# Attention scores as three 64-row products on the halves of the array, with negated scores, a chained minimum and wider exponentials

## The chip, the cores and the metric

The kernel runs on one core of a Trainium2 chip. The metric is device time in microseconds (us), the median of the executions shown. The core's engines work side by side and meet at semaphores: TensorE (PE; its weight loads are PEld), VectorE (DVE), ScalarE (ACT), GpSimd (POOL) and SyncE (SP), which issues most of the transfers.

## The reference

One transformer block over 2304 tokens (a 48 x 48 grid) of 768 channels, 12 heads of 64 channels, all in fp32. Cut to the part that the change touches:

```python
q, k, v = (qkv[0], qkv[1], qkv[2])                    # 12 heads, 2304 tokens, 64 channels
attn = jnp.einsum('bqc,bkc->bqk', q * scale, k)
attn = (attn.reshape(B * nh, H, W, H, W) + rel_h[:, :, :, :, None] + rel_w[:, :, :, None, :]).reshape(...)
attn = jax.nn.softmax(attn, axis=-1)
out = jnp.einsum('bqk,bkc->bqc', attn, v)
```

Before it stand a layer norm and the product for q, k and v; behind it the output projection, a second layer norm and a two-layer MLP with GELU.

## The kernel before

The kernel has four phases, one after the other: `phase_qkv` (norm, q, k, v and the products with the relative position tables, all written to DRAM), `phase_attention`, `phase_proj` and `phase_mlp`. The change lies in the attention phase and in what feeds it.

To reach fp32 accuracy with one-pass products (type fp32r), q, k, v and the probabilities are split into a high and a low part. A tile of queries holds the 64 high rows of q on partitions 0 to 63 and the 64 low rows on 64 to 127; the keys stand twice, on both halves of the partitions, the high part and the low part side by side along the columns. One product over all 128 rows is thus (high q + low q) times one part of k, and two products that accumulate give all four terms.

The phase works through 72 groups (12 heads, 6 groups of 384 queries), each of nine steps `s`. In step `s` of group `g` a tile of 128 queries (`qt = s // 3`) meets a chunk of 768 keys (`c = s % 3`):

- PE (L762): four score products of 384 columns (two halves `j` of the chunk, each with two parts of k; L787) into one of two `score_ps` buffers; then six fp32 transposes of 128 x 128 (L799) of probabilities that are eleven steps old, for two tiles of 128 keys; then four products of transposed probabilities with the values (L812), twelve steps old. Once in a group (`s == 4`) three small fold products (L780) stand ahead of the scores and put the finished output back with the queries on the partitions.
- DVE (L830): one instruction (L836) adds the bias to 768 columns of scores, writes them to `probs` and takes the row maximum of the chunk into `max`; then the low parts of two transposed tiles (`pT_lo`, L846). After each third step a small reduction (L850) makes the negated maximum of the three chunks. Once in a group it scales and writes the output (L857 to L867).
- ACT (L879): two copies of transposed probabilities to the high part (`pT_hi`, L886), then an exponential over 768 columns with its row sum (L898), three steps behind the scores. Its bias is the negated maximum, so it waits for `maxed`.
- POOL (L741): the bias of the next chunks, two additions per step (L753), in three buffers.
- SP (L671): loads queries (L578, two transfers per group) and position terms one group ahead, keys (L687) and values one head ahead.

The order on each engine is the order of the code. The steps of groups 4 to 71 run in a loop (L651) over two groups; with two groups per pass, the slot in which the keys of a head lie has an address that is only known at run time, and each score product is preceded by an instruction that works it out (ISA in the order of PE below).

Of the kernel before, what the change touches and what calls it, by code (L numbers as in the profile page):

```python
# [14 lines left out]
P = 128  # L15
GRID = 48
TOK = GRID * GRID
C = 768
NH = 12
# [10 lines left out]
LOWEST = -3.0e38  # L30
# [59 lines left out]
def phase_qkv(nc, io, con, scr, front):  # L90
# [11 lines left out]
    with ExitStack() as ctx:  # L102
# [78 lines left out]
        with nc.Block() as block:  # L181
# [220 lines left out]
            def _(act):  # L402
# [4 lines left out]
                def read_out(u, ch, oc):  # L407
# [84 lines left out]
            def _(v):  # L492
# [42 lines left out]
                def constants():  # L535
# [4 lines left out]
                    v.tensor_scalar(con["q_bias"][:, :], con["qk_b"][:, 0:KC], SCALE, None, ALU.mult).then_inc(bias_done, 1)  # L540
# [33 lines left out]
def load_queries(sp, scr, front, gi, h):  # L574

    p = gi % 2
    for part in range(2):
        sp.dma_start(front["queries"][p][part * HD:(part + 1) * HD, :].bitcast(F32),  # L578
                     scr["qk"][0, part, ds(h * HD, HD), gi * CH:(gi + 1) * CH]).then_inc(front["q_in"][p], 16)
# [16 lines left out]
def load_first_keys(sp, scr, front, i):  # L596

    dup, part = i // 2, i % 2
    sp.dma_start(front["keys"][dup * HD:(dup + 1) * HD, part * TOK:(part + 1) * TOK].bitcast(F32),
                 scr["qk"][1, part, 0:HD, :]).then_inc(front["k_first"], 16)  # L600


def phase_attention(nc, io, con, scr, front, nxt):
# [9 lines left out]
    with ExitStack() as ctx:  # L613
# [7 lines left out]
        mx = [n_.sb(f"max{i}", [P, 3]) for i in range(6)]  # L621
        nmax = [n_.sb(f"negmax{i}", [P, 1]) for i in range(6)]
        sums = [n_.sb(f"sums{i}", [P, 3, 3]) for i in range(2)]
# [13 lines left out]
        maxed, exped = n_.sem("at_maxed"), n_.sem("at_exped")  # L637
# [5 lines left out]
        def groups(eng, step):  # L643
# [10 lines left out]
            for g in range(GROUPS, GROUPS + 2):  # L654
                group(g, g % 2)

# [11 lines left out]
        with nc.Block() as block:  # L668

            @block.sync  # L670
            def _(sp):  # L671
# [9 lines left out]
                def load_keys(h):  # L681
                    wait(sp, scored, 9 * NCH * (h - 1))
                    passed(sp, sp_passed)
                    slot = (h % 2) * 2 * TOK
                    for dup in range(2):
                        for part in range(2):
                            sp.dma_start(keys[dup * HD:(dup + 1) * HD, ds(slot + part * TOK, TOK)].bitcast(F32),  # L687
                                         scr["qk"][1, part, ds(h * HD, HD), :]).then_inc(k_in, 16)
# [16 lines left out]
                def head(h, more=True):  # L705
                    for gi in range(NCH):
# [10 lines left out]
                        if gi == 1 and more:  # L717
                            load_keys(h + 1)
# [5 lines left out]
                head(0)  # L724
                with sp.Fori(1, NH - 1) as h:
                    head(h)
                head(NH - 1, more=False)
# [33 lines left out]
            def _(pe):  # L761
                def step(g, p, s):  # L762
                    n, qt, c = 9 * g + s, s // 3, s % 3
                    bank = score_ps[(p + s) % 2]
                    if s == 0 and not none(g):
                        pe.wait_ge(q_in[p], 32 * (g // 2) + 32)
# [728 lines left out]
```

## Time and profile before

| | us |
|---|---|
| median of 3 executions | 2934.86 |
| lowest, highest | 2930.48, 2936.13 |
| span of the profiled execution | 2933.5 |
| PE busy in it | 2851.2 |
| DVE busy | 1957.9 |
| ACT busy | 1566.9 |
| POOL busy | 1235.5 |

The span is the time from the first to the last instruction of the profiled execution, and the only time of its own that is shown of that execution; it lies within the range of the three. The attention phase begins at 465.7 us (first score product) and its last score products start at 1840 us; the steps of the last two groups without scores follow. A PE that is busy all the time is not PE at its peak: products overlap, and the records' ends are modelled. What counts for PE is from start to start.

### The profile page before, as it was taken

The page shows a single profiled execution, that of the slowest core. Times are in us where ns is not written, and L with a number is a line of the kernel's source. Part 1 is how long each engine was busy: PE and PEld are TensorE (multiplying, and loading weights), DVE is VectorE, ACT ScalarE, POOL GpSimd, SP SyncE. Part 2 cuts the span into 40 slices and gives each one's busy share as a digit, 9 for nine tenths or more (in the row PEclk, how much of TensorE's full clock was granted, in tenths as well). Part 3 has the DMA queues.
Part 4 walks back from the last instruction along what each step waited for, and adds up shares of the span by engine and source line. Part 5 has one row for each costly group of instructions (what it writes and reads, how often), then busy time and mean ns, then how long its engine had stood idle before and what let it go on. Part 6 is the DMA issues. An engine that isn't in the chain of part 4 may idle for free. (4 is left out here: it accounts for less than half of the span.)

```text
span 2933.5 us, 61870 instructions
## 1 busy us (share of the span) xinstructions
PE 2851.2 (97%) x18036; PEld 2806.7 (96%) x18036; DVE 1957.9 (67%) x4320; ACT 1566.9 (53%) x3444; POOL 1235.5 (42%) x1467
## 2 busy tenths in 40 slices
PE   5999998999999999999999999898999999999999
PEld 5999997999999999999999999798999999999999
DVE  7632325999999999999999999676434444443443
ACT  4333325888888888888888888533111111111110
POOL 3200005777777777777777777363000001000000
PEclk9999999999999999999999999999999999999999
DMA  5468785132131231231321310496210115210101
GB/s 163 157 195 249 242 237 165 24 73 61 34 70 35 60 72 32 60 72 23 72 62 32 70 35 23 135 301 226 86 47 33 48 48 198 75 48 32 48 17 49
DMA packets 259261, 272.07 MB, mean 93 GB/s; under 512 B 98240, under 2 KB 228800, under 8 KB 256000
## 3 DMA queue, kind: packets, MB, share of 16 engines
q1 hardware_dynamic: 249872, 229.99, 27.2%
q0 software_dynamic: 9328, 41.29, 4.5%
q8 instruction: 35, 0.57, 0.1%
q14 instruction: 26, 0.21, 0.0%
HBM read 172.36 MB, written 98.87 MB: 92 GB/s over the span
## 5 line engine op out<-in xcount | busy, mean ns | idle before, releaser
L753 POOL TENSOR_TENSOR pr_o<-rel 128x384 f32<-128x384 f32 x864 | 707.7, 840 | 238.1 <-DVE max L836 207.8
L886 ACT ACTIVATE pT_hi<-turn_ps 128x384 fp32r<-128x384 f32 x1296 | 566.0, 489 | 189.9 <-PE turn_ps L799 189.9
L846 DVE TENSOR_TENSOR pT_lo<-turn_ps,pT_hi 128x384 fp32r<-128x384 f32 x1296 | 659.1, 550 | 4.0 <-ACT pT_hi L886 2.9
L898 ACT ACTIVATE probs<-probs,negmax 128x768 f32<-128x768 f32 x648 | 608.3, 939 | 8.7 <-DVE negmax L850 8.7
L787 PE MATMUL score_ps<-keys,queries 128*128 (+1 forms) x2592 | 571.3, 341 | 11.8 <-PEq L181 6.7
L799 PE MATMUL turn_ps<-ident,probs 128*128 128x128 f32 x3888 | 531.6, 272 | 3.0 <-DVE pT_lo L846 2.8
L799 PEld LDWEIGHTS turn_ps<-ident,probs 128*128 128x128 f32 x3888 | 463.7, 140 | 27.6 <-DVE pT_lo L846 5.4
L812 PE MATMUL out_ps<-pT_hi,values 128*128 128x384 f32 x1296 | 489.5, 378 | 0.1
L787 PEld LDWEIGHTS score_ps<-keys,queries 128*128 128x128 f32 x2592 | 460.7, 189 | 15.5 <-issue 7.9
L836 DVE CUSTOM_DVE_ANT_0 probs<-score_ps,pr_o 128x768 f32<-128x768 f32 x432 | 411.4, 952 | 92.6 <-POOL pr_o L753 51.4
L812 PE MATMUL out_ps<-pT_lo,values 128*128 128x384 f32 x1296 | 435.2, 336 | 0.0
L753 POOL TENSOR_TENSOR bias<-rel 128x384 f32<-128x384 f32 x432 | 353.9, 840 | 103.2 <-DVE max L836 103.2
L1342 ACT ACTIVATE pr_o<-ml_h_ps,ml_b 128x384 f32<-128x384 f32 x96 | 55.7, 582 | 498.6 <-PE ml_h_ps L1160 498.6
L1263 POOL COPY ml_b<-mlp_b 128x3 f32<-128x3 f32 x16 | 5.5, 346 | 676.4 <-ACT pr_o L1342 663.7
L812 PEld LDWEIGHTS out_ps<-pT_lo,values 128*128 128x128 f32 x1296 | 246.1, 190 | 0.0
L812 PEld LDWEIGHTS out_ps<-pT_hi,values 128*128 128x128 f32 x1296 | 244.8, 189 | 0.5 <-DVE pT_lo L846 0.4
L346 PE MATMUL qkv_ps<-xT_hi,keys 128*128 (+1 forms) x864 | 234.3, 343 | 1.4 <-POOL keys L295 1.4
L1364 DVE TENSOR_TENSOR ml_acc<-ml_acc,ml_o_ps 128x384 f32<-128x384 f32 x192 | 106.4, 554 | 193.2 <-PE ml_o_ps L1310 193.2
L1375 DVE CAST ml_h_hi<-pr_o 128x384 fp32r<-128x384 f32 x144 | 52.2, 363 | 271.9 <-ACT pr_o L1342 271.9
L836 DVE CUSTOM_DVE_ANT_0 probs<-score_ps,bias 128x768 f32<-128x768 f32 x216 | 206.2, 954 | 25.3 <-PE score_ps L787 12.1
L1160 PE MATMUL ml_h_ps<-ml_xT,keys 128*128 128x384 f32 x864 | 155.8, 337 | 7.8 <-ACT pr_o L1342 7.8
L346 PEld LDWEIGHTS qkv_ps<-xT_hi,keys 128*128 128x128 f32 x864 | 161.0, 192 | 2.0 <-POOL keys L295 1.8
(142 smaller groups left out, 4823.3 us busy)
## 6 DMA issues: line engine op xcount, KB each, us to landing
qk_parts<-qkv_parts SPq DMA_DIRECT2D x72, 384.0 KB, 2.7
keys<-qk_parts SPq DMA_DIRECT2D x48, 576.0 KB, 8.8
ml_raw<-in_w_up SPq DMA_DIRECT2D x16, 1152.0 KB, 6.1
ml_raw<-in_w_down SPq DMA_DIRECT2D x16, 1152.0 KB, 5.4
rel_q<-qk_parts POOLq DMA_DIRECT2D x48, 288.0 KB, 4.8
v_parts<-qkv_parts SPq DMA_DIRECT2D x36, 384.0 KB, 3.8
queries<-qk_parts SPq DMA_DIRECT2D x144, 96.0 KB, 2.4
values<-v_parts SPq DMA_DIRECT2D x36, 384.0 KB, 3.5
```

The source lines that it names most:

```text
L346: last = pe.matmul(ps[oc][:, 0:CH], wt[:, w0:w0 + P], xt[:, k, ds(ch * CH, CH)], start=(k == 0 and q == 0), stop=(k == KC - 1 and q == 2))
L753: last = pool.tensor_tensor(bias[c][:, half * CH:(half + 1) * CH].rearrange("p (a h w) -> p a h w", h=BH, w=BW), rows, cols, ALU.add)
L787: last = pe.matmul(bank[:, j, 0:CH], qg[p][:, qt * P:(qt + 1) * P], keys[:, ds(slot + (part * TOK + c * KEYS + j * CH), CH)], start=(part ...
L799: last = pe.transpose(turn_ps[kt % 3][:, t * P:(t + 1) * P], probs[3 * p2 + t][:, kt * P:(kt + 1) * P], con["ident"][:, :])
L812: last = pe.matmul(out_ps[:, 0:CH], values[:, kt, :], part[kt % 6][:, :], start=(kt == 0 and q == 0), stop=(kt == TT - 1 and q == 1))
L836: v.tensor_tensor_reduce(out=probs[tile][:, c * KEYS:(c + 1) * KEYS].rearrange("p (a b) -> p a b", b=CH), in0=bank[:, :, 0:CH], in1=bias[c ...
L846: v.tensor_tensor(pT_lo[kt % 6][:, :], turn_ps[kt % 3][:, 0:CH], pT_hi[kt % 6][:, :].bitcast(F32), ALU.subtract).then_inc(lo_done, 1)
L886: act.activation(pT_hi[kt % 6][:, :], turn_ps[kt % 3][:, 0:CH], ACT.Copy).then_inc(hi_done, 1)
L898: act.activation(at, at, ACT.Exp, bias=nmax[tile][:, 0:1], accum_out=sums[p2][:, qt, c:c + 1]).then_inc(exped, 1)
L1160: last = pe.matmul(bank[:, 0:CH], w[:, w0:w0 + P], xT[:, part, k, :], start=(k == 0 and q == 0), stop=(k == KC - 1 and q == 2))
L1342: act.activation(y[f][:, :], h_ps[f][:, 0:CH], ACT.Gelu, bias=b1[(j // 3) % 2][:, f:f + 1]).then_inc(gelu, 1)
L1364: v.tensor_tensor(at, at, o_ps[r % 3][:, 0:CH], ALU.add).then_inc(added, 1)
```

## The change

Each half of the array, 64 rows, now makes products of its own. Queries lie as high and low part side by side along the columns, the same on both halves of the partitions. The keys are no longer doubled: of each chunk of 768, the first 384 keys lie on partitions 0 to 63 and the other 384 on 64 to 127. A step has three pairs of products (high q with high k, high q with low k, low q with high k; low with low is left out); the two of a pair have half the rows each, 384 columns each, and write to two different banks. The queries move into a part of the keys' buffer that became free; the buffer that they had is renamed `small`, and the MLP phase goes on using it.

q is scaled with a negative factor, so scores come out negated. The DVE instruction takes a minimum, and its start value for the second and third chunk is the minimum of the chunk before (`low[tile][:, c - 1:c]`, with a wait on `added` for it); the reduction of three maxima falls away, and the third value is at once the bias of the exponential, which now has scale -1 and waits for `added`. Exponentials run over 1152 columns, two for a tile of queries instead of three, and the waits for `exped` are counted anew. PE walks in `pair_groups`: its loop body is twelve groups (two heads) long, so all addresses of keys are constants. On SP, queries need four transfers per group instead of two; the keys' four transfers per head have half the bytes each, in pieces of 384 columns.

```diff
-                        bias, scale = con["q_bias"][:, col:col + 1], SCALE
+                        bias, scale = con["q_bias"][:, col:col + 1], -SCALE
...
 def load_queries(sp, scr, front, gi, h):
...
+    for half in range(2):
+        for part in range(2):
+            sp.dma_start(front["queries"][p][half * HD:(half + 1) * HD, part, :].bitcast(F32),
+                         scr["qk"][0, part, ds(h * HD, HD), gi * CH:(gi + 1) * CH]).then_inc(front["q_in"][p], 16)
...
+def keys_of(keys, slot, half, part):
+
+    at = slot * 2 * TOK + part * TOK // 2
+    return keys[half * HD:(half + 1) * HD, at:at + TOK // 2].rearrange("p (c t) -> p c t", t=CH)
...
+def half_keys(scr, part, rows, half):
+
+    return scr["qk"][1, part, rows, :].rearrange("p (c j t) -> p c j t", j=2, t=CH)[:, :, half, :]
...
+            for g in range(2 * NCH):
+                group(g, g % 2, g // NCH)
+            with eng.Fori(1, NH // 2) as i:
+                for k in range(2 * NCH):
+                    group(2 * NCH * i + k, k % 2, k // NCH)
...
-                        for part in range(2):
+                        for i, (qp, kp) in enumerate(((0, 0), (0, 1), (1, 0))):
+                            at = slot * 2 * TOK + kp * TOK // 2 + c * CH
                             for j in range(2):
-                                last = pe.matmul(bank[:, j, 0:CH], qg[p][:, qt * P:(qt + 1) * P],
-                                                 keys[:, ds(slot + (part * TOK + c * KEYS + j * CH), CH)],
-                                                 start=(part == 0), stop=(part == 1))
+                                rows = slice(j * HD, (j + 1) * HD)
+                                last = pe.matmul(bank[:, j, 0:CH], qg[p][rows, qp, qt * P:(qt + 1) * P],
+                                                 keys[rows, at:at + CH], start=(i == 0), stop=(i == 2))
...
+                    if c:
+                        v.wait_ge(added, n)
...
-                            scale=1.0, scalar=LOWEST, op0=ALU.add, op1=ALU.max,
-                            accum_out=mx[tile][:, c:c + 1]).then_inc(added, 1)
+                            scale=1.0, scalar=low[tile][:, c - 1:c] if c else HIGHEST, op0=ALU.add, op1=ALU.min,
+                            accum_out=low[tile][:, c:c + 1]).then_inc(added, 1)
...
-                    if c == 2 and not none(g):
-                        v.wait_ge(added, n + 1)
-                        v.tensor_reduce(nmax[tile][:, :], mx[tile][:, :], axis=AX.X, op=ALU.max,
-                                        negate=True).then_inc(maxed, 1)
...
-                        act.wait_ge(maxed, 3 * g2 + qt + 1)
-                        at = probs[tile][:, c * KEYS:(c + 1) * KEYS]
-                        act.activation(at, at, ACT.Exp, bias=nmax[tile][:, 0:1],
-                                       accum_out=sums[p2][:, qt, c:c + 1]).then_inc(exped, 1)
+                        act.wait_ge(added, 9 * g2 + 3 * qt + 3)
+                        at = probs[tile][:, half * TOK // 2:(half + 1) * TOK // 2]
+                        act.activation(at, at, ACT.Exp, scale=-1.0, bias=low[tile][:, 2:3],
+                                       accum_out=sums[p2][:, qt, half:half + 1]).then_inc(exped, 1)
```

Two places in the order show what moves. The first is PE in one step of its loop: values' products of one step, scores and transposes of the next. Before:

```order
L812 MATMUL out_ps<-pT_hi,values 128x384
L812 MATMUL out_ps<-pT_lo,values 128x384
L787 ISA
L787 MATMUL score_ps<-keys,queries 128x384
L787 ISA
L787 MATMUL score_ps<-keys,queries 128x384
L787 ISA
L787 MATMUL score_ps<-keys,queries 128x384
L787 ISA
L787 MATMUL score_ps<-keys,queries 128x384
L799 MATMUL turn_ps<-ident,probs 128x128 x3
```

And now, where the queries go by the name of the keys' buffer:

```order
L837 MATMUL out_ps<-pT_hi,values 128x384
L837 MATMUL out_ps<-pT_lo,values 128x384
L813 MATMUL score_ps<-keys 128x384 x6
L824 MATMUL turn_ps<-ident,probs 128x128 x3
```

Six products of half the rows stand where four full ones and their address instructions stood; what lies around them has not moved. In this printed order PE's loop was rows 1205 to 1444 (two groups) and is rows 1645 to 2801 (twelve groups).

The second place is DVE around the third chunk of a tile of queries, with what each instruction waits for. Before:

```order
L836 ISA probs4,max4<-score_ps0,bias2 128x768 [waits at_biased,at_turned,at_scored]
L836 ISA max4 128x1
L846 TENSOR_TENSOR pT_lo0<-turn_ps0,pT_hi0 128x384 [waits at_hi_done]
L846 TENSOR_TENSOR pT_lo1<-turn_ps1,pT_hi1 128x384 [waits at_hi_done]
L850 TENSOR_REDUCE negmax4<-max4 128x1 [waits at_added]
L867 RECIPROCAL rinv0<-total0 128x3 [waits at_inverted]
L836 ISA probs5,max5<-score_ps1,pr_o0 128x768 [waits at_biased,at_turned,at_scored]
```

And now:

```order
L863 ISA probs4,low4<-score_ps0,bias2,low4 128x768 [waits at_added,at_biased,at_turned,at_scored]
L863 ISA low4 128x1
L873 TENSOR_TENSOR pT_lo0<-turn_ps0,pT_hi0 128x384 [waits at_hi_done]
L873 TENSOR_TENSOR pT_lo1<-turn_ps1,pT_hi1 128x384 [waits at_hi_done]
L890 RECIPROCAL rinv0<-total0 128x3 [waits at_inverted]
L863 ISA probs5,low5<-score_ps1,pr_o0 128x768 [waits at_biased,at_turned,at_scored]
```

The reduction is gone from behind the two low parts, and the score instruction reads `low` of the chunk before and waits for it.

## Rows read from the trace of the kernel before

**Rows 1.** The page: busy time of PE, share, instructions.
```profile
PE 2851.2 (97%) x18036; PEld 2806.7 (96%) x18036; DVE 1957.9 (67%) x4320; ACT 1566.9 (53%) x3444; POOL 1235.5 (42%) x1467
```
**Rows 2.** Windows: stretch in us, its length, busy time, granted PE clock, DMA.
```profile
1000.00:1400.00 400.00, 400.00 (x2753) 393.64 (x2752) 368.49 (x895) 342.71 (x773) 307.26 (x375) 1.00 0.22 50
```
**Rows 3.** Groups by line, 800 to 1700 us: shapes, count, busy us, mean ns, idle before.
```profile
L898 ACT ACTIVATE probs<-probs,negmax 128x768 f32<-128x768 f32 x422 | 396.2, 939 | 0.0
L787 PE MATMUL score_ps<-keys,queries 128*128 x1688 | 370.5, 340 | 0.0
...
L836 DVE CUSTOM_DVE_ANT_0 probs<-score_ps,pr_o 128x768 f32<-128x768 f32 x282 | 268.5, 952 | 55.0 <-POOL pr_o L753 34.3 <-PE score_ps L787 4.1
...
L836 DVE CUSTOM_DVE_ANT_0 probs<-score_ps,bias 128x768 f32<-128x768 f32 x140 | 133.6, 954 | 15.0 <-PE score_ps L787 8.2
...
L850 DVE TENSOR_REDUCE negmax<-max 128x1 f32<-128x3 f32 x141 | 20.6, 146 | 0.0
```
**Rows 4.** Waits, 800 to 1700 us: total us, times, longest.
```profile
ACT pT_hi L886 <- PE turn_ps L799: 123.8, 375, 0.7
...
DVE probs L836 <- POOL pr_o L753: 34.3, 47, 0.8
DVE probs L836 <- PE score_ps L787: 12.3, 72, 0.2
```
**Rows 5.** Timeline of PE, two steps, the first with folds: start us, us, instruction.
```profile
1197.26 0.78 PE L780 MATMUL score_ps<-fold,oT 128*128 128x64 f32 x6
1197.85 0.95 PE L787 MATMUL score_ps<-keys,queries 128*128 x4
...
1199.20 0.42 PE L812 MATMUL out_ps<-pT_hi,values 128*128 128x384 f32 x1
1199.46 0.33 PE L812 MATMUL out_ps<-pT_lo,values 128*128 128x384 f32 x1
1199.63 0.34 PE L812 MATMUL out_ps<-pT_hi,values 128*128 128x384 f32 x1
1199.81 0.34 PE L812 MATMUL out_ps<-pT_lo,values 128*128 128x384 f32 x1
1199.99 0.88 PE L787 MATMUL score_ps<-keys,queries 128*128 x4
1200.70 0.82 PE L799 MATMUL turn_ps<-ident,probs 128*128 128x128 f32 x6
1201.28 0.42 PE L812 MATMUL out_ps<-pT_hi,values 128*128 128x384 f32 x1
```
**Rows 6.** Timeline of DVE, the steps that follow.
```profile
1200.83 0.28 DVE L857 TENSOR_TENSOR o<-score_ps,rinv 128x128 f32<-128x128 f32 x1
...
1201.29 0.95 DVE L836 CUSTOM_DVE_ANT_0 probs<-score_ps,bias 128x768 f32<-128x768 f32 x1
...
1202.16 1.02 DVE L846 TENSOR_TENSOR pT_lo<-turn_ps,pT_hi 128x384 fp32r<-128x384 f32 x2
1203.10 0.15 DVE L850 TENSOR_REDUCE negmax<-max 128x1 f32<-128x3 f32 x1
...
1203.24 0.93 DVE L836 CUSTOM_DVE_ANT_0 probs<-score_ps,pr_o 128x768 f32<-128x768 f32 x1
```
**Rows 7.** Timeline of ACT in the same steps.
```profile
1203.28 0.88 ACT L886 ACTIVATE pT_hi<-turn_ps 128x384 fp32r<-128x384 f32 x2 [0.26 <-PE turn_ps L799]
1204.04 0.94 ACT L898 ACTIVATE probs<-probs,negmax 128x768 f32<-128x768 f32 x1
```
**Rows 8.** Timeline of PE in the phase before: products of 190 columns.
```profile
340.16 0.28 PE L358 MATMUL rel_ps<-rel_lo,rel_q 128*128 128x190 f32 x1
340.27 0.27 PE L358 MATMUL rel_ps<-rel_hi,rel_q 128*128 128x190 f32 x1
```
**Rows 9.** Timeline of PE where the MLP's loop turns back (at 2243.7 us).
```profile
2243.59 0.33 PE L1310 MATMUL ml_o_ps<-pr_w_hi,ml_h_hi 128*128 128x384 f32 x1
2243.76 0.33 PE L1310 MATMUL ml_o_ps<-pr_w_lo,ml_h_hi 128*128 128x384 f32 x1
```
**Rows 10.** Line L787: idle of PE before it (us, times), by what ended it.
```profile
  PEq L181: 6.7, 1
```
**Rows 11.** Line L578, transfers of queries: count, issue ns min/median/max, first and last start.
```profile
L578 SPq DMA_DIRECT2D queries<-qk_parts x144: 472/512/1511, 390.7 to 1803.0; - x144
```

More of the change, by code:

```diff
@@ L620, in phase_attention @@
         pT_lo = [n_.sb(f"pT_lo{i}", [P, CH], F32R) for i in range(6)]
-        mx = [n_.sb(f"max{i}", [P, 3]) for i in range(6)]
-        nmax = [n_.sb(f"negmax{i}", [P, 1]) for i in range(6)]
-        sums = [n_.sb(f"sums{i}", [P, 3, 3]) for i in range(2)]
+        low = [n_.sb(f"low{i}", [P, 3]) for i in range(6)]
+        sums = [n_.sb(f"sums{i}", [P, 3, 2]) for i in range(2)]
         total = [n_.sb(f"total{i}", [P, 3]) for i in range(2)]
@@ L655, in groups, with pair_groups, group @@
                 group(g, g % 2)
+        def pair_groups(eng, step):
+            def group(g, p, slot):
+                for s in range(9):
+                    step(g, p, s, slot)
+            for g in range(2 * NCH):
[3 more added lines that the diff above has]
+                    group(2 * NCH * i + k, k % 2, k // NCH)
+            for g in range(GROUPS, GROUPS + 2):
+                group(g, g % 2, 0)
         def earlier(g, p, s, lag):
@@ L703, in store, with head @@
                     sp.dma_start(dst, o[gi % 2][:, :, :]).then_inc(o_out[gi % 2], 16)
[L705 removed]
+                def head(h, slot, more=True):
                     for gi in range(NCH):
@@ L723, in _ @@
                     .then_inc(nxt["w_in"], 16)
[L724 to L727, printed above, removed]
+                head(0, 0)
+                with sp.Fori(0, NH // 2 - 1) as pair:
+                    for slot in (1, 0):
+                        head(2 * pair + (1 if slot else 2), slot)
+                head(NH - 1, 1, more=False)
                 for s in range(2):
@@ L761, in _, with step @@
             def _(pe):
-                def step(g, p, s):
+                def step(g, p, s, slot):
                     n, qt, c = 9 * g + s, s // 3, s % 3
@@ L814, in step @@
                             last.then_inc(multiplied, 1)
-                groups(pe, step)
+                pair_groups(pe, step)
             @block.vector
@@ L1407, in build @@
         }
-        keys, small = n.sb("keys", [P, 4 * TOK], F32R), n.sb("queries", [P, 3, CH], F32R)
+        keys, small = n.sb("keys", [P, 4 * TOK], F32R), n.sb("small", [P, 3, CH], F32R)
         front = {
-            "keys": keys, "queries": [small[:, i, :] for i in range(2)],
+            "keys": keys, "queries": [keys[:, TOK + 2 * i * CH:TOK + 2 * (i + 1) * CH].rearrange("p (a c) -> p a c", a=2) for i in range(2)],
             "terms": [n.sb(f"rel{i}", [P, 3, 2 * GRID]) for i in range(2)],
```

39 lines of the change are left out of this document (17 added, 22 removed).

## The prediction

> **What bounds the kernel now.** I read the busy times first: PE is busy 97% of the span [rows 1]. The windows then say where that matters: in a stretch of 400 us from the middle of attention PE has no idle time at all, at a granted clock of 1.00 (2.4 GHz), while DVE is busy 368.5 us of it, ACT 342.7 and POOL 307.3 [rows 2]. The groups by line give the pace: 282 + 140 score instructions of DVE in 900 us are 2.133 us a step, 19.2 us a group of nine [rows 3]. The waits have no row of PE at all; ACT waits for PE's transposes (124 us of 900) and DVE for scores [rows 4]. DVE's 0.7 us once a group is put down to POOL, but it is PE's fold step: there the scores start late, behind the folds.
>
> A busy PE proves little, so the timeline of PE decides, from start to start [rows 5]. A plain step is four products with the values from 1199.20 to 1199.99 (0.79 us), four scores to 1200.70 (0.71, so 0.178 each) and six transposes to 1201.28 (0.58): 2.08 us. The folds add 1197.26 to 1197.85, 0.59 us, once a group. Nine steps and the folds make 19.3, against 19.2 measured. PE issues without a gap, so the attention phase is as long as PE's list of starts, and only a shorter list makes it shorter. DVE's and ACT's savings buy nothing by themselves; they are worth the room they leave when PE gets faster.
>
> **The change part by part.** I price 639 steps (71 groups): the first group, still without transposes, runs at DVE's pace and gains nothing. All is set against the span of 2933.5 us; the median of the runs is 1.4 us above it.
>
> *Scores.* Four products at 0.178 go, three pairs come. No row shows a product of 64 rows, so a pair is bounded. Least: it takes one start, 0.178. Its halves have separate rows and separate banks, and a start costs by columns. Then a step loses 0.178 us: 639 x 0.178 = -113 us. Most: each half takes a whole start, 6 x 0.178 = 1.07 for 0.71, +0.36 a step, +227 us. Between them: every product brings a weight load, and no load with its product follows the last in less than about 0.11 us, whether 190 columns stream (340.16 to 340.27, [rows 8]) or 128 (the six transposes: 0.82 less the last one's 0.27, over five starts, [rows 5]). If loads of different halves still take turns, six cost 0.66 for 0.71: -0.05 a step, -32 us. I take the least, because what has to be shared between the halves of a pair is nothing that the program names, but this is the weakest term here. The Trainium skill, TensorEngine Tiling, Key Properties, says that different tiles can execute weight loads and matmuls in parallel; by it the sum would have the -113 us, and no run here has shown it yet.
>
> *Changes of mode.* PE goes from 128 rows to 64 and back in every step, twice. Bounds: nothing, as the passage from fp32 transposes to fp32r products costs nothing on balance (the first product's successor comes 0.26 us later, at 1199.46, but the first itself follows the last transpose early: 0.58 us for six); or the whole tail of a product, the 0.34 us that it is recorded to last [rows 5] less the 0.18 to the next start, 0.16 each, +0.32 a step, +204 us. I take a tenth of that, 0.016, as the nearest row shows nothing: 639 x 2 x 0.016 = +20 us.
>
> *The rest of PE.* The address instructions ahead of the scores go; PE never waited for them, nothing gained. The loop body grows from two groups to twelve, taken five times. Where the MLP's loop, 439 rows long in the printed order, turns back, the next product starts 0.17 us after the last, no gap [rows 9]; attention's new body is 1156 rows, and whether it comes back as smoothly no row says. Bounds: 0, and five times the 6.7 us that PE idled once before attention's first instructions [rows 10], 34 us. I take 2 us each, +10 us.
>
> *DVE.* The reduction (146 ns, one in three steps, [rows 3]) costs 0.06 us of DVE's time, from 1203.10 to the reciprocal's start. A step of DVE is then 0.87 + 0.94 = 1.81 (1201.29 to 1202.16 to 1203.10, [rows 6]), with 0.46 for the output (1200.83 to 1201.29) and 0.08 for the reciprocal once a group: 9 x 1.81 + 0.54 = 16.8 us a group. PE's new group is 19.2 - 9 x 0.178 = 17.6. That leaves DVE 0.8 us, 0.09 a step, to pass semaphores in. The added wait is for DVE's own instruction before the two low parts, 0.94 us earlier: free; behind it would queue the low parts, for which PE's value products wait. The start value from memory in place of a constant has no row: between nothing and 0.15 us, the whole of the small reduction that reads the same values; six of nine steps have it, at the upper end 0.9 us a group, which just uses up the room. So DVE comes level with PE without passing it; I charge 0.2 us a group, +14 us, between 0 and the 1.6 that PE gains.
>
> *ACT.* Two exponentials of 1152 columns for three of 768: at 0.94 us each [rows 7] three are 2.82, and two at most 2 x 1.41, the same, so nothing is lost in sum. ACT's 342.7 of 400 us becomes at most 94% of a faster step. But two long ones follow one another: such a step has 0.76 (1203.28 to 1204.04) + 1.41 of work and a short read, up to 0.3 us over a step of 1.96. The first lag eats the 0.26 that ACT now waits for PE, the second delays the high parts by some 0.3. DVE takes them only when its score instruction is over: the first of the pair that starts at 1203.28 is done at about 1203.7, and DVE comes at about 1204.1 (1203.24 + 0.87, [rows 6]). Covered, by little; if that cover is gone, each group has three such places of up to 0.3 us.
>
> *POOL* has 307 of 400 us busy, 84% of the faster step: not late. *SP* issues 4 + 6 + 1 transfers in a group for 2 + 6 + 1: 11 x 0.51 [rows 11] = 5.6 us of 17.6, and queries are fetched a group ahead. Keys land a head ahead. Nothing on the path.
>
> Sum: -113 + 20 + 10 + 14 = **-69 us**, a span of 2864.5, a median of **2866 us**.
>
> **The rivals.**
>
> *Loads take turns.* PE's weight loads run without a pause now; if the array takes one at a time whatever its rows, six of 0.11 pace the scores. For it: no pair of starts in this trace is closer than 0.11. -32 us, with half the small charges -22 or so: 2913.
>
> *The change of mode empties the array.* Slower, and one mechanism: at each border between 64-row and 128-row products PE waits until the last product is out, 0.16 us, twice a step, at the scores' start and at the transposes'. With the pairs at their best a step changes by -0.178 + 0.32 = +0.14: 639 x 0.146 = +93, 3028 us. It decides from 0.089 us a change: below that the pairs still win. Against it: changes of type cost nothing on balance [rows 5]; for it: every start in the stage today is of one form, 128 x 128, so no row can exclude it. The Trainium skill, TensorEngine Tiling, Key Properties, says that changing the tiling mode, not just the tile, drains TensorE. If a drain is a whole tail, that rule gives this rival's 3028.
>
> *The halves don't run together.* The change then does not do what it says: +227, about 3163 us. Against it: separate rows, separate banks. For it: nothing seen, but no row of the opposite either.
>
> **How the numbers follow.** Forecast 0.42, at 2815 to 2895 of its own; loads in turn 0.18 (2890 to 2930); emptied array 0.25 (2945 to 3060, the upper end with loads in turn); halves one after the other 0.10; gains and charges that cancel 0.05. What this measurement can tell from no change is about 0.2%, 6 us. Faster 0.42 + 0.16 = 0.58, same 0.07 (the cancelling case and the edge of the turns), slower 0.35. The range runs from 2815, where the pairs give all and cost nothing, to 3035, just past the emptied array; it leaves out the halves one after the other, the emptied array's upper end and a little below, about 0.17.
>
> **What would show it.** In the timeline of PE after: two score products starting almost together, pairs 0.17 to 0.18 us apart, says the pairs work; starts at a steady 0.11 say that loads take turns; at 0.175, that halves don't run together. The start of the first score after the last value product, and of the first transpose after the last score, against 0.18, give the price of a change of mode. A plain step should be near 1.95 us for 2.08, a group 17.8 for 19.2; DVE's waits for scores should shrink and its busy share rise above 95% in the stage; the granted clock should stay at 1.00 there. A gap in PE at the loop's five turns would show the longer body. The forecast is wrong if either border costs over 0.09 us or the pairs need over 0.24 us.

## The result, and the profile after

| | median us | runs | ratio to the kernel before, 95% interval |
|---|---|---|---|
| before | 2934.71 | 4 | |
| after | 3051.69 | 4 | 1.040 [1.0387, 1.0413] |

The changed kernel is 117 us slower. It lies above the range of the prediction (2815 to 3035), and on the other side of no change. The span of its profiled execution is 3051.0 us against 2933.5; the first scores start at 463.5 us where they started at 465.7, the last at 1957.3 where they started at 1840, so the whole loss lies in the attention phase. The page's line of busy times, which answers to [rows 1], and the line of the queue that brings instructions (packets, MB, share of 16 engines):

```profile
PE 2963.9 (97%) x19332; PEld 2632.8 (86%) x19332; DVE 1975.9 (65%) x4104; ACT 1516.6 (50%) x3012; POOL 1234.1 (40%) x1467
...
q8 instruction: 130, 2.13, 0.3%
```

PE is as busy as before, and its weight loads now are not: 96% before, 86% after. The windows (stretch, its length, busy time of PE, PEld, DVE, ACT and POOL, granted PE clock, DMA), the first of them that of [rows 2], the second around one turn of PE's loop, the third the part of it in which PE works again:

```profile
1000.00:1400.00 400.00, 397.06 (x2873) 313.86 (x2873) 343.42 (x768) 301.94 (x596) 282.01 (x345) 1.00 0.21 50
...
1203.00:1210.00 7.00, 4.47 (x22) 3.57 (x22) 2.36 (x5) 2.04 (x4) 2.69 (x4) 0.76 0.26 65
1205.50:1208.20 2.70, 2.67 (x13) 2.24 (x14) 0.96 (x2) 0.39 (x1) 0.07 (x1) 0.51 0.27 63
```

All other engines have become less busy in the same 400 us: DVE 343 us where it had 368, POOL 282 for 307. They wait for a slower PE, which still issues nearly without idle time. What became slower is therefore PE's own list. The timeline of PE, from start to start, as in [rows 5]:

```profile
1199.68 0.33 PE L837 MATMUL out_ps<-pT_lo,values 128*128 128x384 f32 x1
1199.86 0.34 PE L837 MATMUL out_ps<-pT_hi,values 128*128 128x384 f32 x1
1200.03 0.34 PE L837 MATMUL out_ps<-pT_lo,values 128*128 128x384 f32 x1
1200.30 0.79 PE L813 MATMUL score_ps<-keys 64*128 64x384 f32 x6
1201.02 0.87 PE L824 MATMUL turn_ps<-ident,probs 128*128 128x128 f32 x6
1201.65 0.42 PE L837 MATMUL out_ps<-pT_hi,values 128*128 128x384 f32 x1
...
1202.26 0.34 PE L837 MATMUL out_ps<-pT_lo,values 128*128 128x384 f32 x1
1205.53 1.33 PE L813 MATMUL score_ps<-keys 64*128 64x384 f32 x6 [2.94 <-issue]
1206.79 1.54 PE L824 MATMUL turn_ps<-ident,probs 128*128 128x128 f32 x6
```

Take the time from the last value product on. Before it was 0.18 to the first score, 0.71 for the scores and 0.58 for the transposes: 1.47 us [rows 5]. Now it is 0.27, 0.72 and 0.63: 1.62 us, although the scores have three starts in place of four. The step is 0.15 us longer where it should have been 0.18 shorter. The last rows are one of the loop's turns: no engine keeps PE waiting, the idle 2.94 us are put down to "issue", and the two groups behind it run at a granted clock of 0.51, about the lower level of 1.2 GHz.

The pairs themselves are as they were forecast. The same view, cut off at 1200.304 us and at 1200.584 us, shows how many products have started by then:

```profile
1200.30 0.44 PE L813 MATMUL score_ps<-keys 64*128 64x384 f32 x2
...
1200.30 0.62 PE L813 MATMUL score_ps<-keys 64*128 64x384 f32 x4
```

Two products have started within 4 ns of each other, and so have the two of the second pair. Where the time went shows in the intervals between starts. They are worked out from all starts between 700 and 1640 us, as medians in ns, pairs from first start to first start; steps with folds are left out of the second and third line. The last column is an experiment that is told below, in which all products of a step have 64 rows.

| from start to start | before | after | all of a step at 64 rows |
|---|---|---|---|
| last value product to first score | 177 | **268** | (waits for a bank) |
| first pair (or product) to the second | 180 | **280** | 279 |
| the second to the third | 175 | 176 | 175 |
| last score to first transpose | 176 | **265** | **173** |
| first transpose to the second | 109 | **165** | |
| later transposes | 109 | 109 | |

Wherever products of 128 rows follow products of 64 rows, or the other way round, the first start comes 0.09 us late, and the one behind it is late once more, by 0.10 or 0.056. That makes 0.091 + 0.100 + 0.089 + 0.056 = 0.336 us a step, for 0.175 that the fourth start gives back: +0.16 a step, +103 us over 639 steps. The other 14 or so are the loop's turns, as the experiments show.

Two things can be read from these starts. The delays are the same in nearly every step (268 to 269 ns for the first score, from the tenth to the ninetieth percentile), which a wait for another engine would not be. And the second delay is not the change's own: it follows a start for which PE had to pause. In the last column the second pair is late without any change of rows, behind scores that had waited for a bank; and in the kernel with fewer visits below, 112 transposes started late, at 128 rows throughout, and the next one followed at 165 ns (median) in place of 109. So the change makes PE pause, and the pause costs twice.

The waits, 800 to 1700 us (total us, times, longest), answer to [rows 4]:

```profile
ACT pT_hi L909 <- PE turn_ps L824: 196.0, 196, 5.3
...
PEld score_ps L813 <- DVE low L863: 85.0, 339, 0.3
DVE probs L863 <- PE score_ps L813: 84.1, 258, 3.8
...
PEld turn_ps L824 <- issue: 76.2, 303, 0.4
...
PE score_ps L813 <- issue: 8.4, 3, 2.9
```

The rows of PEld are the late starts, 0.25 us each (85.0 / 339, 76.2 / 303). Before, the weights of the first score were loaded while the product ahead of it ran: the load starts at 1199.81, the score at 1199.99. Now both start at 1200.30 (the first line is of the kernel before):

```profile
1199.81 0.73 PEld L787 LDWEIGHTS score_ps<-keys,queries 128*128 128x128 f32 x4
...
1200.30 0.47 PEld L813 LDWEIGHTS score_ps<-keys 64*128 64x128 f32 x6 [0.25 <-DVE low L863]
```

The first of the rows of PEld is put down to DVE, but wrongly: the instruction that frees the bank of the scores at 1200.30 is two steps older, and the timeline of DVE has it done long before:

```profile
1196.87 0.96 DVE L863 CUSTOM_DVE_ANT_0 probs<-score_ps,pr_o 128x768 f32<-128x768 f32 x1
...
1199.10 1.02 DVE L863 CUSTOM_DVE_ANT_0 probs<-score_ps,pr_o,low 128x768 f32<-128x768 f32 x1 [0.33 <-PE score_ps L813]
...
1201.32 1.02 DVE L863 CUSTOM_DVE_ANT_0 probs<-score_ps,bias,low 128x768 f32<-128x768 f32 x1 [0.26 <-PE score_ps L813]
```

The bank's reader ends at 1197.8, 2.5 us before the scores start. It is now DVE that waits for scores in most steps (258 of 388). Last, the groups by line of the same stretch, which answer to [rows 3]:

```profile
L921 ACT ACTIVATE probs<-probs,low 128x1152 f32<-128x1152 f32 x258 | 324.9, 1259 | 0.0
L813 PE MATMUL score_ps<-keys 64*128 64x384 f32 x2322 | 307.6, 370 | 8.4 <-issue 8.4
...
L863 DVE CUSTOM_DVE_ANT_0 probs<-score_ps,bias,low 128x768 f32<-128x768 f32 x130 | 132.0, 1015 | 23.0 <-PE score_ps L813 23.0
L863 DVE CUSTOM_DVE_ANT_0 probs<-score_ps,pr_o,low 128x768 f32<-128x768 f32 x129 | 131.3, 1018 | 68.8 <-POOL pr_o L778 39.9 <-PE score_ps L813 28.9
L863 DVE CUSTOM_DVE_ANT_0 probs<-score_ps,pr_o 128x768 f32<-128x768 f32 x129 | 123.6, 958 | 36.3 <-PE score_ps L813 32.3
```

With a start value from memory (`low` among the inputs) the score instruction takes 1015 to 1018 ns, without one 958. Three exponentials of 939 ns became two of 1259.

The Trainium skill, TensorEngine Tiling (Array Packing), Key Properties, says that a change of the tiling mode, not of the tile alone, drains TensorE, and that different tiles can load weights and multiply in parallel. This trace agrees with both: 0.336 us a step at the changes, 4 ns between the two of a pair.

### The profile page after: what moved, and what is told of

Its sections match the earlier page's. It is cut to its first block and busy times, and to the rows that moved or that the text cites. A ratio compares the mean times of both kernels' runs of the same rounds, so it can differ in the third digit from the quotient of the medians.

```text
span 3051.0 us, 63259 instructions
## 1 busy us (share of the span) xinstructions
PE 2963.9 (97%) x19332; PEld 2632.8 (86%) x19332; DVE 1975.9 (65%) x4104; ACT 1516.6 (50%) x3012; POOL 1234.1 (40%) x1467
## 3 DMA queue, kind: packets, MB, share of 16 engines
q8 instruction: 130, 2.13, 0.3%
## 5 line engine op out<-in xcount | busy, mean ns | idle before, releaser
L824 PE MATMUL turn_ps<-ident,probs 128*128 128x128 f32 x3888 | 570.5, 283 | 2.4 <-DVE pT_lo L873 2.4
L824 PEld LDWEIGHTS turn_ps<-ident,probs 128*128 128x128 f32 x3888 | 416.1, 141 | 165.1 <-issue 123.1
L921 ACT ACTIVATE probs<-probs,low 128x1152 f32<-128x1152 f32 x432 | 544.0, 1259 | 9.2 <-DVE low L863 9.2
L813 PE MATMUL score_ps<-keys 64*128 64x384 f32 x3888 | 521.5, 374 | 20.3 <-issue 10.8
L813 PEld LDWEIGHTS score_ps<-keys 64*128 64x128 f32 x3888 | 311.6, 188 | 172.9 <-DVE low L863 144.1
L863 DVE CUSTOM_DVE_ANT_0 probs<-score_ps,pr_o,low 128x768 f32<-128x768 f32 x216 | 219.9, 1018 | 115.8 <-POOL pr_o L778 65.6
L863 DVE CUSTOM_DVE_ANT_0 probs<-score_ps,pr_o 128x768 f32<-128x768 f32 x216 | 206.9, 958 | 64.6 <-PE score_ps L813 48.6
L863 DVE CUSTOM_DVE_ANT_0 probs<-score_ps,bias,low 128x768 f32<-128x768 f32 x216 | 219.3, 1015 | 40.1 <-PE score_ps L813 36.8
```

The source lines that it names most:

```text
L813: last = pe.matmul(bank[:, j, 0:CH], qg[p][rows, qp, qt * P:(qt + 1) * P], keys[rows, at:at + CH], start=(i == 0), stop=(i == 2))
L824: last = pe.transpose(turn_ps[kt % 3][:, t * P:(t + 1) * P], probs[3 * p2 + t][:, kt * P:(kt + 1) * P], con["ident"][:, :])
L863: v.tensor_tensor_reduce(out=probs[tile][:, c * KEYS:(c + 1) * KEYS].rearrange("p (a b) -> p a b", b=CH), in0=bank[:, :, 0:CH], in1=bias[c ...
L921: act.activation(at, at, ACT.Exp, scale=-1.0, bias=low[tile][:, 2:3], accum_out=sums[p2][:, qt, half:half + 1]).then_inc(exped, 1)
```

## The experiments

Theory: changes between 64 and 128 rows cost PE some 0.34 us a step, more than the fourth start gives back; loop turns add little; DVE and ACT don't matter. Rivals: the pairs cost more than one start; the loop's long body; the chained minimum or the wide exponential holds PE up. The medians of the kernel before beside the experiments were 2938.08 us (the first three and the long loop alone) and 2937.68 us (the others), some 3 us above that beside the changed kernel; ratios are each to its own.

**Only DVE and ACT changed.** The kernel before with negated scores, chained minimum and two exponentials; scores stay at four products of 128 rows.

```diff
-                            scale=1.0, scalar=LOWEST, op0=ALU.add, op1=ALU.max,
-                            accum_out=mx[tile][:, c:c + 1]).then_inc(added, 1)
+                            scale=1.0, scalar=low[tile][:, c - 1:c] if c else HIGHEST, op0=ALU.add, op1=ALU.min,
+                            accum_out=low[tile][:, c:c + 1]).then_inc(added, 1)
...
-                            at = probs[tile][:, c * KEYS:(c + 1) * KEYS]
+                            at = probs[tile][:, half * TOK // 2:(half + 1) * TOK // 2]
```

> The kernel before with the change's VectorE and ScalarE parts alone (negated scores, chained minimum, exponentials of 1152 columns); scores stay four products over 128 rows in a loop of two groups. Theory: all of the +117 us comes from TensorE's changes between 64-row and 128-row products and from its long loop body, and TensorE paces the stage here as before, so this takes 2935 us (2929 to 2941). Rival: the chained minimum, whose instruction lasts 1018 ns for 958 in two of three steps, or the wide exponentials hold TensorE up; then 2950 us or more.

Measured: 2939.23 us, ratio 1.0005 [0.9995, 1.0014]. Nothing, in either direction. The windows of the stage:

```profile
1000.00:1400.00 400.00, 400.00 (x2749) 392.70 (x2748) 370.06 (x833) 322.65 (x647) 307.12 (x375) 1.00 0.22 50
```

ACT has 20 us less to do and DVE 1.6 more than in [rows 2]; PE is as full as before, and so the time is the same.

**One more visit in each step.** The changed kernel with the first tile's three transposes placed between the second and the third pair: the same products, four changes a step in place of two.

```diff
-                    if not none(g):
-                        for i, (qp, kp) in enumerate(((0, 0), (0, 1), (1, 0))):
...
+                    if not none(g):
+                        pairs((0, 1))
                     if turn:
...
+                        transposes(2 * u)
+                    if not none(g):
+                        pairs((2,))
+                    if turn:
+                        transposes(2 * u + 1)
```

> The changed kernel with one more change of mode each way per step: the three transposes of the first tile stand between the second and the third pair of scores. Nothing else is added. Theory: in the changed kernel's trace a plain step pays 0.34 us for going to 64 rows and back (0.09 late and 0.10 for the unprepared weights of the first pair, 0.09 late and 0.06 at the first transpose), so this adds 639 x 0.34 = +215 us: 3267 us (3240 to 3290). Rival: the toll is a wait for the score bank or for the probabilities that stands once a step whatever the order; then 3052 us, as the changed kernel.

Measured: 3278.54 us, ratio 1.116 [1.1141, 1.1179]; 227 us above the changed kernel. One step in PE's timeline:

```profile
1200.35 0.62 PE L827 MATMUL score_ps<-keys 64*128 64x384 f32 x4
1200.90 0.55 PE L817 MATMUL turn_ps<-ident,probs 128*128 128x128 f32 x3
1201.38 0.44 PE L827 MATMUL score_ps<-keys 64*128 64x384 f32 x2
1201.74 0.55 PE L817 MATMUL turn_ps<-ident,probs 128*128 128x128 f32 x3
...
1202.92 0.62 PE L827 MATMUL score_ps<-keys 64*128 64x384 f32 x4
```

A step is 2.57 us for 2.23: 0.34 for one more visit to 64 rows, which is what the intervals above sum to. Nothing was added but the changes, so they are the price.

**Fewer visits.** The changed kernel with the scores of two steps in one place: five visits in a group for nine.

```diff
+                    if not none(g) and s % 2 == 0:
+                        scores(g, p, s, slot)
+                        if s < 8:
+                            scores(g, p, s + 1, slot)
```

> The changed kernel with the scores of two steps issued together (steps 0+1, 2+3, 4+5, 6+7, and 8 alone): five visits to 64 rows in a group instead of nine. Theory: four tolls of 0.34 us fall away in each of 71 groups, -95 us: 2956 us (2945 to 2975, the upper part if VectorE is then waited for). Rival: the toll belongs to the scores of each step (their operands or banks) and not to the change of mode; then 3052 us.

Measured: 3013.5 us, ratio 1.0253 [1.0236, 1.027]; 38 us below the changed kernel, where 95 were expected. Two steps in PE's timeline, two of the waits, 800 to 1700 us, and DVE's low parts in the second step:

```profile
1198.68 1.32 PE L800 MATMUL score_ps<-keys 64*128 64x384 f32 x12
1199.93 0.87 PE L831 MATMUL turn_ps<-ident,probs 128*128 128x128 f32 x6
...
1201.17 0.34 PE L844 MATMUL out_ps<-pT_lo,values 128*128 128x384 f32 x1
1201.34 0.93 PE L831 MATMUL turn_ps<-ident,probs 128*128 128x128 f32 x6
1202.29 0.41 PE L844 MATMUL out_ps<-pT_hi,values 128*128 128x384 f32 x1
```

```profile
DVE pT_lo L880 <- ACT pT_hi L916: 50.2, 136, 1.2
...
PE score_ps L800 <- issue: 16.4, 4, 5.1
```

```profile
1201.12 1.02 DVE L880 TENSOR_TENSOR pT_lo<-turn_ps,pT_hi 128x384 fp32r<-128x384 f32 x2 [0.39 <-ACT pT_hi L916]
```

The changes that are gone are saved: the transposes at 1201.34 follow the last value product at 0.17 us, and within a visit the second step's scores follow the first's at 177 ns (median), though they have a bank, keys and a wait of their own. The price goes with the change, not with the scores of a step. But the transposes without a visit ahead of them then take 0.95 us to 1202.29, and 0.71 in the mean (700 to 1640 us), in place of the 0.57 of the kernel before. They come 1.4 us after the six before them, and the three `turn_ps` banks are free only when DVE has made the low parts (here from 1201.12); DVE in turn waits for ACT's copies, 50.2 us where after had 0.5 and before had no such row. Four such places in each of 71 groups are 38 us of the 57 that are missing. The turns cost more, too: the four groups that hold one are together 27 us longer than others, 16 in the changed kernel. This direction of the theory holds in PE's intervals, and the time fell less than its size.

**Fewer visits, and the exponentials of 768 columns.** Was it the wide exponential that kept ACT's copies back? The same kernel with the arithmetic of DVE and ACT of before.

```diff
-                        at = probs[tile][:, half * TOK // 2:(half + 1) * TOK // 2]
+                        at = probs[tile][:, c * KEYS:(c + 1) * KEYS]
```

> The scores of two steps together, as in the run with fewer changes of mode (3013.5 us where 2956 was expected), but with VectorE and ScalarE as in the kernel before: three maxima and a reduction, exponentials of 768 columns. Theory: there ScalarE came late with the high parts, since two exponentials of 1152 columns in a row do not fit beside the two copies in a step without scores (1.39 us between transposes), and transposes then wait for their banks; exponentials of 768 columns are shorter, so most of the missing 57 us comes back: 2965 us (2955 to 2985). Rival: VectorE's order alone holds the transposes; then 3010 us.

Measured: 3006.48 us, ratio 1.0236 [1.0219, 1.0253]; 7 of the 57 missing us came back. That explanation fell: DVE waits for ACT's copies even more.

```profile
DVE pT_lo L879 <- ACT pT_hi L919: 78.2, 179, 1.3
```

The transposes without a visit ahead of them still take 0.71 us in the mean, and the 7 us lie mostly in the turns, 18 us for 27. That the ring of three banks holds the transposes is read from the timeline; no run tests it.

**All products at 64 rows.** Scores, transposes and value products all in halves, so that only the folds change the mode, once a group. The halves of a transpose and of the output need banks of their own; PSUM's banks then leave one buffer for scores, two for transposes, and the halves of the output are added once a group. DVE and ACT compute as before, with DVE's output step ahead of its low parts; PE's groups are written out.

```diff
+                                for h in range(2):
+                                    rows = slice(h * HD, (h + 1) * HD)
+                                    last = pe.transpose(turned_to(kt)[:, h, t * HD:(t + 1) * HD],
+                                                        probs[3 * p2 + t][rows, kt * P:(kt + 1) * P],
+                                                        con["ident"][rows, rows])
...
+        score_ps = [n_.ps("score_ps", [P, 2, 512])] * 2
+        turn_ps = [n_.ps(f"turn_ps{i}", [P, 2, 512]) for i in range(2)]
+        out_ps = n_.ps("out_ps", [P, 2, 512])
```

> Everything of a step stays in 64-row products: scores in three pairs as in the change, and now the transposes (each as two halves of 64 queries, in two banks) and the value products too (each as two halves of 64 keys, into two banks, which ScalarE and VectorE add up once a group). Only the folds, once a group, use all rows. VectorE and ScalarE work as in the kernel before (three maxima, 768 columns), the score bank is single, two pairs of banks take the transposes, and TensorE's groups are written out without a loop. Theory: only the change of mode costs, and pairs take the time of one product: a step is 3 x 0.175 + 6 x 0.109 + 4 x 0.175 = 1.88 us for 2.07, a group with folds (0.65), their two changes of mode (0.34) and some 0.5 us of new waits 18.4 for 19.2: 2880 us (2860 to 2935, if VectorE or the single score bank is waited for). Rival: 64-row work is dear in itself; then twelve transposes of 0.11 and eight value products add 0.65 us or more per step: above 3100 us.

Measured: 3014.68 us, ratio 1.0262 [1.0245, 1.0279]. The time was missed by far; the point in dispute was not. PE's timeline, DVE's in the same step, and two waits, 800 to 1700 us:

```profile
1201.70 0.80 PE L821 MATMUL score_ps<-keys 64*128 64x384 f32 x6
1202.34 0.70 PE L834 MATMUL turn_ps<-ident,probs 64*128 64x64 f32 x12
1203.20 0.44 PE L850 MATMUL out_ps<-pT_hi,values 64*128 64x384 f32 x2 [0.17 <-issue]
...
1203.80 0.37 PE L850 MATMUL out_ps<-pT_lo,values 64*128 64x384 f32 x2
1204.10 0.88 PE L813 MATMUL score_ps<-fold,oT 128*128 128x64 f32 x6
```

```profile
1200.68 0.96 DVE L874 CUSTOM_DVE_ANT_0 probs<-score_ps,bias 128x768 f32<-128x768 f32 x1
```

```profile
PEld score_ps L821 <- DVE max L874: 120.8, 312, 0.9
...
PE score_ps L821 <- DVE o L886: 27.1, 45, 0.6
```

Transposes of 64 rows follow the scores at 173 ns (median) where transposes of 128 rows need 265: the late start goes with the change of rows, not with the scores or with the change from fp32r to fp32. And where this kernel does change, from its value products to the folds, the start is late again, 265 ns for 174 before. The single bank of scores, which DVE must read first, took the gain: the scores at 1201.70 start when DVE's instruction of 1200.68 is over, and the row puts 121 of 900 us of idle weight loads down to it. Whether it would pay with banks for two score buffers was not tried, since there are none.

**The fourth pair.** The changed kernel with the product of both low parts as a fourth pair.

```diff
-                        for i, (qp, kp) in enumerate(((0, 0), (0, 1), (1, 0))):
+                        for i, (qp, kp) in enumerate(((0, 0), (0, 1), (1, 0), (1, 1))):
```

> The changed kernel with a fourth pair of 64-row products in each step (low part of the query times low part of the key, added to the same sums): it does more than the reference asks, and so prices one pair by itself, with no further change of mode. Theory (the two halves of a pair run side by side, and a pair takes one start): 639 steps x 0.175 = +112 us, 3164 us (3155 to 3175). Rival (loads of the two halves take turns): +0.22 a step or more, 3192 us and above; if the halves ran one after the other, 2 x 0.175 a step, 3275 us.

Measured: 3179.3 us, ratio 1.0821 [1.0803, 1.0839]; 128 us above the changed kernel, between the two expectations. PE's timeline and its wait, 600 to 1900 us, where the changed kernel has 10.8 us in four:

```profile
1201.77 0.96 PE L813 MATMUL score_ps<-keys 64*128 64x384 f32 x8
...
1204.17 0.96 PE L813 MATMUL score_ps<-keys 64*128 64x384 f32 x8
```

```profile
PE score_ps L813 <- issue: 21.9, 4, 6.2
```

A step is 2.40 us for 2.23, so the pair costs 0.17, one start, 639 x 0.174 = 111 us; the turns of the still longer loop cost 11 more. With 3 us by which the kernel before was slower in this comparison that is 125. The loads of a pair don't take turns: the rivals asked for 0.22 a step or more, and the step says 0.17. The expectation had forgotten the turns.

**The scores alone.** The changed kernel's scores, keys, queries and loop with the arithmetic of DVE and ACT of before.

```diff
-                            scale=1.0, scalar=low[tile][:, c - 1:c] if c else HIGHEST, op0=ALU.add, op1=ALU.min,
+                            scale=1.0, scalar=LOWEST, op0=ALU.add, op1=ALU.max,
...
-                        act.wait_ge(added, 9 * g2 + 3 * qt + 3)
+                        act.wait_ge(maxed, 3 * g2 + qt + 1)
```

> The changed kernel's scores (64-row pairs, the layout of keys and queries, the long loop) with the arithmetic of VectorE and ScalarE of the kernel before: three maxima and a reduction, exponentials of 768 columns. Theory (VectorE and ScalarE wait for TensorE, so what the change does there is worth nothing while TensorE paces): 3052 us (3045 to 3058), the time of the changed kernel. Rival (the chained minimum with a start value, or the wide exponential, holds TensorE up): below 3040 us.

Measured: 3055.29 us, ratio 1.0403 [1.0386, 1.042]; the changed kernel has 1.040. Together with the first experiment: all of the loss is in the scores and the loop, none of it, and no gain, in DVE and ACT.

**The long loop alone.** The kernel before with PE's loop over twelve groups.

```diff
+            with eng.Fori(1, NH // 2) as i:
+                for k in range(2 * NCH):
+                    group(2 * NCH * i + k, k % 2, k // NCH)
...
-                                                 keys[:, ds(slot + (part * TOK + c * KEYS + j * CH), CH)],
+                                                 keys[:, slot * 2 * TOK + part * TOK + c * KEYS + j * CH:slot * 2 * TOK + part * TOK + c * KEYS + (j + 1) * CH],
```

> The kernel before with the change's loop of twelve groups on TensorE and constant key addresses; nothing else is changed. Theory: where the long body turns back (four times) its instructions are no longer at hand and TensorE stands for some 3 us and then runs at a lower granted clock for a while, 2.7 to 4.6 us per turn in the changed kernel: +15 us, 2950 us (2944 to 2956). Rival: the stalls at the turns belong to the new transfers or the 64-row products; then 2935 us.

Measured: 2956.37 us, ratio 1.0061 [1.0045, 1.0078]: +18 us, at the upper end of what was expected. Its trace has the same stops, 11.3 us ahead of the scores in four turns, with no product of 64 rows.

**No loop.** The changed kernel with PE's 72 groups written out.

```diff
-            for g in range(2 * NCH):
-                group(g, g % 2, g // NCH)
-            with eng.Fori(1, NH // 2) as i:
-                for k in range(2 * NCH):
-                    group(2 * NCH * i + k, k % 2, k // NCH)
+            for g in range(GROUPS):
+                group(g, g % 2, (g // NCH) % 2)
```

> The changed kernel with TensorE's 72 groups written out, no loop on that engine; all else as in the change. Theory: the four turns of the loop cost 4.5 us each, as 18 us did in the kernel before with the long loop: 3034 us (3028 to 3040). Rival: instructions that are never used twice stall TensorE wherever they are fetched; then 3052 us or more.

Measured: 3039.31 us, ratio 1.035 [1.0333, 1.0368]: 12 us below the changed kernel, 15 when each is set against the kernel before beside it. The changed kernel's trace says the same: from fold to fold, the four groups that hold a turn are 2.7 to 4.6 us longer than others, 16 us in all. The idle time before PE's scores (10.8 us in four turns, 600 to 1900 us) is gone from its trace. The instruction at the loop's end, changed kernel and kernel before (ns: least, median, most; first and last start):

```profile
L676 PEldq COMPARE_BRANCH  x5: 83/3587/3872, 950.6 to 1957.9; - x5
```

```profile
L651 PEldq COMPARE_BRANCH  x34: 76/213/223, 573.6 to 1840.9; - x34
```

A turn of the short loop takes 0.2 us, one of the long loop 3.6. The queue that brings instructions moved 2.13 MB for 0.57, so the long body is probably fetched anew in each pass; that is inferred, not tested. The amount alone does not stop PE: the kernel without a loop moves 1.88 MB and has no such stop. Without turns the change still costs 3.5%: the change of rows alone is slower than before.

No kernel of the study is faster than the one before. The only edits that cost it nothing are those of DVE and ACT, and they gain nothing.

## Why the prediction was wrong, point by point

- **What bounds the kernel**: right. PE's list of starts set the pace before and after. The run with DVE's and ACT's edits alone stayed within 0.1%, and the changed scores alone gave the whole loss.
- **The pairs, -113 us**: right. Two starts within 4 ns, pairs 175 ns apart, and a fourth pair priced at 0.17 a step. The weakest term by its own words was the one that held. What spoke for loads in turn, that no two starts lie closer than 0.11 us, was misread: in [rows 5] the last transpose starts at 1201.25 (its end less 0.27), and a value product at 1201.28.
- **The changes of mode, +20 us**: this is the step that failed. "I take a tenth of that, 0.016, as the nearest row shows nothing": measured are 0.336 us a step for the two changes, 0.168 each, +215 us, ten times the term and just over its upper bound of 204. The row that it leaned on was a passage from fp32 to fp32r, both at 128 x 128; it says nothing of a change of rows, and the all-64 kernel shows the two apart (173 ns from fp32r to fp32 without a change of rows, 265 with). A row of another kind of change was taken for a near one, and the rule of the Trainium skill that spoke against the change was left to a rival at 0.25.
- **The rival "the change of mode empties the array"** is what happened, as far as the rows tell: a net +0.146 a step forecast, +0.16 measured; 3028 us forecast, 3039 measured without the loop's turns. That the sums agree so well is in part luck: the rival put the whole tail of 0.16 before the first start of each change, and the first start was 0.09 late, the rest fell to the second. It decides from 0.089 us a change, and the price was twice that. Its range of 2945 to 3060 holds the measured time, but its upper end was meant for loads in turn, which did not come; the prediction's own range ended at 3035. That the price is a drain is argued from its place and size and from the weight loads that no longer run ahead; what happens inside the array, no run tells.
- **The longer loop body, +10 us**: its bounds of 0 and 34 held, its size was low: about 15 us by the run without a loop, 16 by the groups of the trace, 18 by the loop alone on the kernel before. It turns back four times, not five, at some 4 us each. The MLP's loop of 439 rows, which turns without a gap [rows 9], was no guide to one of 1156 rows.
- **DVE, +14 us**: nothing of it is in the time. The start value costs 0.06 us in six of nine steps, 0.36 a group, within its bounds of 0 and 0.15 each; the reduction saves 0.06 in three. So the chain adds work to DVE, and with PE at 20.9 us a group there is room for it. That DVE's busy share would rise above 95% and its waits for scores shrink came out the other way, 86% of 400 us and 84.1 us of waits for 12.3 in [rows 4], because the group it was read against, 17.8 us, never came.
- **ACT, POOL and SP, nothing**: right. Two exponentials take 2.52 us for 2.82 of three; less than the bound of 2 x 1.41, and worth nothing here. The cover of the high parts that was called thin was not needed.
- **What would show it**: the borders were named as the place to look, with a limit of 0.09 us each. At the first start alone each border is 0.09 late, and with the start behind it 0.15 to 0.19. The granted clock stayed at 1.00 in the stage, as forecast, but for the loop's turns.
- **The sum**: -112 for the pairs, +215 for the changes of mode and +16 for the turns are +119, which is what the attention phase grew by from its first score to its last; +20 in place of +215 is nearly the whole miss.

## What to carry to other kernels

Halves of the array do run side by side, but a visit to them from work at 128 rows costs about 0.34 us of PE here, two starts of 384 columns: use them for whole stretches or for a visit that saves more than that, and count the visits, not the products. Price a kind of transition that no row shows by a run that does nothing else, and when the nearest row is a transition of another kind, let the range carry the whole of its upper bound. A longer loop body has a price at its turns, which only a trace of such a body shows.

## What was not expected of the hardware

- The price of a change lies in two places: the first start comes 0.09 us late and the second follows it late again, by 0.10 us for products of 384 columns and 0.056 for transposes. The second delay also stands behind pauses without a change of rows. Looking at the border alone finds half of the price.
- Twelve transposes of 64 x 64 take 0.52 us of PE (1200.29 to 1200.81, the all-64 kernel) where six of 128 x 128 take 0.58.
- A turn of a loop of 1156 rows stops PE for about 3 us, and behind three of the four stops the granted clock is low: 0.51 in the window above, with transposes recorded at 1.54 us for 0.87. Behind the first stop the clock stayed at 1.00 (954.5 to 957.2 us), and that turn lengthened its group by 2.7 us, the three others by 4.1 to 4.6. With a body longer by twelve groups' fourth pairs the stop was up to 6.2 us, though the branch itself took no longer (3.4 to 3.7 us).
- A start value read from memory makes DVE's score instruction 0.06 us longer (1015 to 1018 ns for 958).
